# Rows of the first two expert tiles picked by a 0/1 matmul in a fused vision-tower kernel

**Trace summary.** The page is one execution under the profiler, slowest core; times in us unless marked ns, Lnnn a source line. Parts: engine busy times, 40 slices in busy tenths (PEclk is TensorE's granted clock), DMA queues, the critical chain, the costliest instruction groups (busy, mean ns, idle before and its releaser), DMA issues.

```text
span 214.1 us, 2877 instructions
## 1 busy us (share of the span) xinstructions
PE 163.6 (76%) x934; PEld 132.9 (62%) x934; DVE 103.6 (48%) x304; ACT 48.4 (23%) x90; POOL 84.0 (39%) x203
## 2 busy tenths in 40 slices
PE   0999998977998872762207899999999999999100
PEld 0677764444555441562103799999999999999000
DVE  1109897699889949456800042322222223301385
ACT  0453343433311120233000222222221222221000
POOL 1699600000000013101775787878877323322111
PEclk9999999999999996555556999999999999999855
DMA  6992299999991000000222900000012100001412
GB/s 200 334 412 83 59 279 297 297 267 287 282 349 50 0 0 2 0 0 0 100 98 77 312 31 3 0 0 3 2 38 77 55 18 21 18 18 40 148 40 85
DMA packets 13632, 23.47 MB, mean 110 GB/s; under 512 B 1531, under 2 KB 10000, under 8 KB 13490
## 3 DMA queue, kind: packets, MB, share of 16 engines
q1 hardware_dynamic: 10862, 18.74, 28.4%
q0 software_dynamic: 1248, 2.76, 3.8%
q10 hardware_dynamic: 1508, 1.80, 2.6%
HBM read 17.98 MB, written 5.31 MB: 109 GB/s over the span
## 4 chain that ended last, share of the span: by engine, by line
PE 68%; DVE 11%; DMA 7%; POOL 5%; issue 5%; ACT 1%; POOLq 0%; DVEq 0%; ACTq 0%
PE ps L998 20%; PE ps L1008 15%; PE ps L845 8%; PE ps L853 7%; PE ps L854 5%; PE ps L899 5%; POOL slot_rows L405 4%; PE ps L833 3%; DMA w1t_s<-in_w1t 2%; DVE stats L642 2%; DVE conv L596 2%; DMA diag_s<-slot_results 2%; DVE conv L608 1%; POOL rstd L393 1%; DMA slot_rows<-sent,slots 1%
## 5 line engine op out<-in xcount | busy, mean ns | idle before, releaser
L998 PE MATMUL ps<-conv 128*128 128x128 f32 x384 | 45.7, 276 | 1.2 <-ACT conv L526 0.9
L998 PEld LDWEIGHTS ps<-conv 128*128 128x128 f32 x384 | 44.8, 192 | 1.9 <-ACT conv L526 1.4
L596 DVE SCALAR_TENSOR_TENSOR conv<-conv,vecs 128x240 f32<-128x240 f32 (+1 forms) x94 | 35.7, 443 | 7.9 <-ACT conv L463 7.4
L1008 PE MATMUL ps<-w_s,conv 128*128 x192 | 33.7, 326 | 0.0
L393 POOL TENSOR_TENSOR rstd<-var,neghalf 128x2 f32<-128x2 f32 (+1 forms) x6 | 4.9, 813 | 70.6 <-DVE var L648 70.6
L1008 PEld LDWEIGHTS ps<-w_s,conv 128*128 128x128 f32 x192 | 30.9, 190 | 0.0
L791 DVE COPY arena<-ps 128x192 f32<-128x192 f32 x16 | 5.7, 357 | 46.5 <-PE ps L1008 39.3
L413 POOL DMA_INDIRECT slot_results<-arena,home x16 | 17.5, 1091 | 25.5 <-DVE arena L791 23.2
L526 ACT COPY conv<-ps 128x256 f32<-128x256 f32 x16 | 6.0, 372 | 74.9 <-PE ps L989 74.9
L853 PE MATMUL ps<-conv,pw_s 128*128 128x288 f32 (+1 forms) x48 | 17.4, 445 | 5.5 <-DVE conv L608 3.8
L777 DVE COPY conv<-w_s 128x1536 f32 x16 | 15.6, 978 | 6.1 <-issue 6.0
(11 more groups left out here) (158 smaller groups left out, 188.5 us busy)
## 6 DMA issues: line engine op xcount, KB each, us to landing
w_s<-in_w SPq DMA_DIRECT2D x8, 576.0 KB, 14.8
w_s<-in_w SPq DMA_DIRECT2D x8, 384.0 KB
slot_rows<-zero SPq DMA_DIRECT2D x1, 2048.0 KB, 22.7
arena<-in_x SPq DMA_DIRECT2D x4, 432.0 KB, 9.5
w_s<-in_w SPq DMA_DIRECT2D x8, 192.0 KB
pw_s<-in_pw SPq DMA_DIRECT2D x1, 1152.0 KB, 11.4
arena<-slot_rows SPq DMA_DIRECT2D x1, 1024.0 KB, 8.0
w1t_s<-in_w1t ACTq DMA_DIRECT2D x1, 576.0 KB, 4.9
```

The source lines that it names most:

```text
L596: ins = nc.vector.scalar_tensor_tensor(out=o, in0=a, scalar=w, in1=o, op0=ALU.mult, op1=ALU.add)
L998: last = mm(p1_ps[i % 2][:, c * P:(c + 1) * P], w1_cur[:, i % 2, k * F + c * P:k * F + (c + 1) * P], xs[:, i % 2, k * P:(k + 1) * P], star ...
L1008: last = mm(y_ps[i % 2], hT[:, i % 2, k * P:(k + 1) * P], w2_flat[:, bass.ds(expert[i] * (FK * D) + k * D, D)], start=(k == 0), stop=(k == ...
```

**Starting point.**

- median of 3 runs: 216.5 us (216.4 to 216.51)
- the profiled execution: 215.94 us
- its span, first to last instruction: 214.1 us
- TensorE matmul busy: 163.6 us, 76% of the span
- VectorE, GpSimd, ScalarE busy: 103.6, 84.0, 48.4 us
- mean granted TensorE clock: 0.891 of full

**Computes.**

```python
# tokenizer: patch embedding, wavelet branch, three fused depthwise convolutions, layer norm
loc  = dwconv(gelu(conv(x, pl_w, pl_b, stride=16)), pl_dw, pl_pw, pl_pwb)
glob = conv(gelu(dwconv(gelu(conv(wavelet_packet(x), pg_w1, pg_b1)), ...)), pg_w2, pg_b2)
h = (1 - gate) * loc + gate * glob
h = relu(dwconv(h, f1...)); h = relu(dwconv(h, f2...)); h = dwconv(loc + h, f3...)
t = concat([cls, layernorm(h)])
# attention without keys in this size: a constant row is added; then a second norm
# feed-forward: each token goes to the best 2 of 8 experts
logits = x @ gate_w + gate_b
y = sum over the token's 2 experts e of weight[e] * (gelu(x @ w1[e] + b1[e]) @ w2[e] + b2[e])
# plus a spectral term: a recurrence over the 37 tokens of each image
```

**Patch.** The first two tiles (NEAR = 2) no longer get their rows from DRAM. VectorE compares the slot numbers with the numbers 0 to 127 (tile 0) and 128 to 255 (tile 1) and so makes a 0/1 matrix `oh` of token against slot, and TensorE multiplies `ht` by it, which gives the rows already transposed in `xg_ps`. The second use of a token is compared alone for tile 0; for tile 1 both uses are. All ten row writes to DRAM stay, and the home numbers of the two tiles are still read back, by a DMA of their own of 64 columns. The pieces read from `xd` begin at tile 2. The sixteen expert numbers are packed by VectorE in two words of eight octal digits; VectorE and TensorE load two registers each and take an expert from them by shift and mask. The combine instructions move ahead of the slots on VectorE; `part`, `wslot`, `ow`, `vseq` and `gm` move behind w1 of tiles 0 and 1. The three matmuls into an overwritten bank go. TensorE computes tiles 0 and 1 in full (the second product of tile 1 included) before it turns the rows of tile 2; ScalarE's order follows; VectorE's wait for the gathered rows and `home` moves from before the results of tile 0 to before those of tile 2.

```diff
@@ -141,6 +146,7 @@
         w2_flat = w2_s[:].rearrange("p e k d -> p (e k d)")
         xg = arena[:, 0:S * XW].rearrange("p (i c) -> p i c", i=S)
+        oh = arena[:, S * XW:S * XW + NEAR * NT * P].rearrange("p (i t s) -> p i t s", i=NEAR, t=NT)
         convf = conv[:].rearrange("p a t c -> p (a t c)")
         hT = convf[:, 0:2 * F].rearrange("p (r f) -> p r f", r=2)
         w1_cur = convf[:, 2 * F + 2 * XW:6 * F + 2 * XW].rearrange("p (r f) -> p r f", r=2)
@@ -245,7 +252,7 @@
         xg_ps = ps[:, 4, 0:XW]
         y_ps = (ps[:, 5, 0:D], ps[:, 6, 0:D])
         spec_ps = [ps[:, b, o:o + D] for b, o in ((7, 0), (7, D), (4, 0), (4, D), (0, 0))]
-        pieces = ((0, 1), (1, 2), (2, 4), (4, 8), (8, S))
+        pieces = ((NEAR, NEAR + 1), (NEAR + 1, NEAR + 2), (NEAR + 2, 8), (8, S))
         def group_cols(g, end):
@@ -286,6 +293,8 @@
             sp.wait_ge(d_sent, 16 * 2 * NT)
             for k, (a, b) in enumerate(pieces):
                 sp.dma_start(xg[:, a:b, :], xd[a * P:b * P, :].rearrange("(i p) c -> p i c", p=P)).then_inc(d_xg[k], 16)
+            sp.dma_start(xg[:, 0:NEAR, D:XW],
+                         xd[0:NEAR * P, D:XW].rearrange("(i p) c -> p i c", p=P)).then_inc(d_xg[len(pieces)], 16)
             sp.wait_ge(d_yd, 16 * S)
             for t in (0, 2, NT - 1):
                 load_y(nc.sync, t)
@@ -721,6 +738,13 @@
             nc.vector.tensor_tensor(lg[:], lg[:], sc[:, 0, :].unsqueeze(2).to_broadcast([P, NT, E]),
                                     ALU.subtract).then_inc(lg_max, 1)
+            dve.wait_ge(lg_exp, 1)
+            link(nc.vector.tensor_tensor(comb[:], pick[:], comb[:], ALU.mult))
+            link(nc.vector.tensor_reduce(sc[:, 1, :], comb[:], AX.X, ALU.add))
+            link(nc.vector.reciprocal(sc[:, 2, :], sc[:, 1, :]))
+            link(nc.vector.tensor_tensor(comb[:], comb[:], sc[:, 2, :].unsqueeze(2).to_broadcast([P, NT, E]), ALU.mult))
+            dve.wait_ge(padded, 6)
+            nc.vector.tensor_copy(combp[:, :, 64:64 + E], comb[:]).then_inc(comb_rdy, 1)
             dve.wait_ge(rank_mm, 1)
             link(nc.vector.tensor_tensor(
                 full_tiles[:].rearrange("p (a e k) -> p a e k", a=E, e=E),
@@ -734,19 +758,44 @@
             link(nc.vector.tensor_reduce(slot_sum[:], slot[:], AX.X, ALU.add))
             dve.wait_ge(slots_rdy, 1)
             nc.vector.tensor_tensor(slots[:, 1, :], slot_sum[:], slots[:, 0, :], ALU.subtract).then_inc(slots_rdy, 1)
+            dve.wait_ge(slots_rdy, 2)
+            link(nc.vector.tensor_tensor(slot_f[:], slots[:], route_s[:, R_OFF:R_OFF + NT].unsqueeze(1).to_broadcast(
+                [P, 2, NT]), ALU.add))
+            column = [route_s[:, R_COL + i * P:R_COL + (i + 1) * P] for i in range(NEAR)]
+            for t in range(NT):
+                nc.vector.tensor_scalar(oh[:, 0, t, :], column[0], slot_f[:, 1, t:t + 1], None,
+                                        ALU.is_equal).then_inc(near_rdy, 1)
+
             link(nc.vector.tensor_tensor(
                 tile_cmp[:], route_s[0:1, R_IOTA:R_IOTA + S * (E - 1)].rearrange("p (i e) -> p i e", i=S),
                 first[0:1, 1:E].unsqueeze(1).to_broadcast([1, S, E - 1]), ALU.is_ge))
             link(nc.vector.tensor_reduce(tile_f[:], tile_cmp[:], AX.X, ALU.add))
-            nc.vector.tensor_copy(tile_e[:], tile_f[:]).then_inc(tile_e_rdy, 1)
-
...
+            link(nc.vector.tensor_tensor(tile_f[:], tile_f[:], route_s[0:1, R_POW:R_POW + S], ALU.mult))
+            link(nc.vector.tensor_reduce(word_f[:], tile_f[:].rearrange("p (k i) -> p k i", k=2), AX.X, ALU.add))
+            nc.vector.tensor_copy(tile_e[:], word_f[:]).then_inc(tile_e_rdy, 1)
+
+            dve.wait_ge(d_w1, 16 * (2 * E + 1))
+            dve.wait_ge(tile_e_rdy, 1)
+            words = [nc.vector.value_load(tile_e[0:1, k:k + 1], min_val=0, max_val=E ** (S // 2) - 1) for k in range(2)]
+
+            def stage_w1(i):
+                expert = words[i // (S // 2)] >> (3 * (i % (S // 2))) & (E - 1)
+                if i >= 2:
+                    dve.wait_ge(p1_mm, i - 1)
+                nc.vector.tensor_copy(w1_cur[:, i % 2, :],
+                                      w1_flat[:, bass.ds(expert * (2 * F), 2 * F)]).then_inc(w1_cur_rdy, 1)
+
+            stage_w1(0)
+            for i in range(1, NEAR):
+                for t in range(NT):
+                    own(nc.vector.tensor_scalar(oh[:, i, t, :], column[i], slot_f[:, 1, t:t + 1], None, ALU.is_equal))
+                dve.wait_ge(v_done, n)
+                for t in range(NT):
+                    nc.vector.scalar_tensor_tensor(out=oh[:, i, t, :], in0=column[i], scalar=slot_f[:, 0, t:t + 1],
+                                                   in1=oh[:, i, t, :], op0=ALU.is_equal,
+                                                   op1=ALU.add).then_inc(near_rdy, 1)
+                stage_w1(i)
+
             dve.wait_ge(slots_rdy, 2)
             for c in range(2):
                 link(nc.vector.tensor_tensor(part[:, c, :, :], slot[:],
@@ -767,24 +816,14 @@
             dve.wait_ge(combt_mm, 1)
             nc.vector.tensor_copy(gm[:], combt_ps[:, 0:TOK]).then_inc(combt_rdy, 1)
-            dve.wait_ge(d_w1, 16 * (2 * E + 1))
-            dve.wait_ge(tile_e_rdy, 1)
-
-            def stage_w1(i):
-                expert = nc.vector.value_load(tile_e[0:1, i:i + 1], min_val=0, max_val=E - 1)
-                if i >= 2:
-                    dve.wait_ge(p1_mm, i - 1)
-                nc.vector.tensor_copy(w1_cur[:, i % 2, :],
-                                      w1_flat[:, bass.ds(expert * (2 * F), 2 * F)]).then_inc(w1_cur_rdy, 1)
-
-            stage_w1(0)
-            stage_w1(1)
-            for k in range(len(pieces)):
-                dve.wait_ge(d_xg[k], 16)
-            link(nc.vector.scalar_tensor_tensor(out=home_f[:], in0=xg[:, :, D + 1], scalar=0.0,
-                                                in1=route_s[:, R_SPARE:R_SPARE + S], op0=ALU.is_equal, op1=ALU.mult))
-            nc.vector.tensor_tensor(home[:], home_f[:], xg[:, :, D + 1], ALU.add).then_inc(home_rdy, 1)
             for i in range(S):
+                if i == NEAR:
+                    for k in range(len(pieces) + 1):
+                        dve.wait_ge(d_xg[k], 16)
+                    link(nc.vector.scalar_tensor_tensor(
+                        out=home_f[:], in0=xg[:, :, D + 1], scalar=0.0, in1=route_s[:, R_SPARE:R_SPARE + S],
+                        op0=ALU.is_equal, op1=ALU.mult))
+                    nc.vector.tensor_tensor(home[:], home_f[:], xg[:, :, D + 1], ALU.add).then_inc(home_rdy, 1)
                 if i + 2 < S:
                     stage_w1(i + 2)
                 dve.wait_ge(p2_mm, i + 1)
@@ -967,17 +1006,26 @@
                           skip_group_check=True)
             last.then_inc(rank_mm, 1)
+            def pick_rows(i):
+                pe.wait_ge(near_rdy, (i + 1) * NT)
+                if i:
+                    pe.wait_ge(xs_rdy, i)
+                for c in range(2):
+                    for t in range(NT):
+                        last = mm(xg_ps[:, c * P:(c + 1) * P], ht[:, t, c * P:(c + 1) * P], oh[:, i, t, :],
+                                  start=(t == 0), stop=(t == NT - 1))
+                last.then_inc(xg_mm, 1)
+
+            pe.wait_ge(padded, 6)
+            pe.wait_ge(ht_rdy, NT)
+            pick_rows(0)
             pe.wait_ge(comb_rdy, 1)
             for t in range(NT):
                 last = nc.tensor.transpose(combt_ps[:, t * P:(t + 1) * P], combp[:, t, :], id_s[:])
             last.then_inc(combt_mm, 1)
             pe.wait_ge(tile_e_rdy, 1)
-            expert = [nc.tensor.value_load(tile_e[0:1, i:i + 1], min_val=0, max_val=E - 1) for i in range(S)]
+            words = [nc.tensor.value_load(tile_e[0:1, k:k + 1], min_val=0, max_val=E ** (S // 2) - 1) for k in range(2)]
             pe.wait_ge(d_w2, 16 * E)
-            pe.wait_ge(combt_rdy, 1)
-
-            for k in range(3):
-                mm(p1_ps[1][:, 0:F // 2], id_s[:], w2_s[:, k, 0:2, :], start=True, stop=True)
             def turn_rows(i):
                 for k, (a, b) in enumerate(pieces):
@@ -1001,18 +1049,27 @@
                 last.then_inc(p1_mm, 1)
             def second_product(i):
+                expert = words[i // (S // 2)] >> (3 * (i % (S // 2))) & (E - 1)
+                if i == 0:
+                    pe.wait_ge(combt_rdy, 1)
                 pe.wait_ge(hT_rdy, i + 1)
                 if i >= 2:
                     pe.wait_ge(y_rdy, i - 1)
                 for k in range(FK):
                     last = mm(y_ps[i % 2], hT[:, i % 2, k * P:(k + 1) * P],
-                              w2_flat[:, bass.ds(expert[i] * (FK * D) + k * D, D)], start=(k == 0), stop=(k == FK - 1))
+                              w2_flat[:, bass.ds(expert * (FK * D) + k * D, D)], start=(k == 0), stop=(k == FK - 1))
                 last.then_inc(p2_mm, 1)
-            turn_rows(0)
             first_product(0)
-            turn_rows(1)
-            for i in range(S):
```

(46 more changed lines are left out.)

1 line of the change is left out of this document (removed).

**Estimate beforehand.** The rows' trip through DRAM was taken to bound the stage before 117.39 us. 9.94 us leaving, less a 1.67 us later start on tile 2, saves 8.27 us: median 208.2 us, range 206.5 to 212.0.

**Effect.** The kernel now needs 4.1% less time.

The changed kernel takes 207.64 us (median of 4, 207.44 to 207.81) against 216.45 before: ratio 0.9593, 95% interval 0.9577 to 0.961. The profiled execution takes 207.71 us, its span is 205.9. Forecast were 208.2 for the median and, for the profiled execution, 207.7 with a span of 205.8.

A forecast was written before the change was run, and what follows sets the result against it.

The forecast's parts named there:

- What leaves: Stretch behind 117.39 us: two of sixteen tiles at 4.84 us and a 0.26 us stall go, together 9.94 us.
- VectorE up to the first selection: After the slot numbers: moved combine instructions cost nothing, slot_f and five compares (1.1 us) let TensorE start at about 101.35.
- TensorE up to tile 2: Selections, transposes and products of tiles 0 and 1 from about 101.35; TensorE can start tile 2 at 119.06 us.
- Rival 1: TensorE's clock does not rise before the first product: 1.8 or 2.6 us later, 210.0 or 210.8 us; chance 0.18.
- Two register loads at nothing: TensorE's two register loads are covered by the ten picks and five transposes: taken as 0, bounds 0 and 1.2 us.
- rival 2: The loads leave TensorE idle for 1.2 us behind the transposes: 209.4 us; chance 0.12.
- The rows through DRAM: GpSimd's row writes, slowed 0.6 to 1.0 us by VectorE's work; first rows land near 118.2 us, before TensorE needs them.
- Rival 3: GpSimd is held for the whole of VectorE's operations; rows land at 120.6 us: 209.7, up to 210.1 us; chance 0.08.
- Register arithmetic: Shift and mask for each of 6 matmuls per second product, costed at nothing, with the rest of 0.325 us as cover.
- rival 4: Shift and mask run in step with each of 96 dynamic matmuls: at 0.25 us each, 16.8 us more, 225 us; chance 0.05.
- The tail: Stores, loads and the last norm behind the last result: 16.9 us, untouched by the change, moving as a block.

The follow-up runs named there:

- early-matmul kernel: Changed kernel plus five matmuls of 384 columns that feed nothing on TensorE, between the rank sums and the first selection: 207.73 us.
- second improved form: Changed kernel with w1 copies on ScalarE, three early matmuls, second selection in its own PSUM bank, VectorE's register loads behind tile 1's compares: 205.64 us.
- words only: Kernel before the change, with TensorE loading two packed words in place of sixteen expert numbers, all sixteen tiles still through DRAM: 217.30 us.

**Why the prediction was right.**

Counted from the start of the last slot instruction, the stretch was forecast at 97.36 - 8.27 = 89.09 us and measured at 88.74. That the span came out within 0.1 us of 205.8 is in part luck: this 0.35 us and the 0.38 lost ahead of the slot numbers cancel. By terms:

- **What leaves**: 2 x 4.84 and the stall of 0.26 us. Right: the period is unchanged and the stall is gone. It took more with it than its idle: the first product behind it took 2.92 us, and takes 2.68 where none stands (129.00).
- **VectorE up to the first selection**: 1.53 us forecast, 1.65 measured (101.85 - 100.20). The five compares took the 1.10 us taken for them; the moved combine instructions were hidden.
- **TensorE up to tile 2**: 19.24 us forecast, 19.36 measured. The clock rose 5.2 us after the picks began; the forecast took 5.3, the late end of its 104.8 to 106.7. That this end fitted was luck: with the same work ahead of it, the kernel with sixteen loads shows a granted clock of 0.82 from 104.35 to 104.55, 3.3 us after its picks began at 101.15, and its selection took 4.03 us. Little hung on it, as the rows would have been the bound 0.2 us earlier. The early-matmul kernel shows the selection at either level (2.39 against 4.61 us). Rival 1 fell. The Trainium skill's rule on transposes (TensorE: Matmul & The Clock Gate, "Part 4: PE-mode transpose") stays open: the clock rose while the transposes ran, behind 4.6 us of plain matmuls, with sixteen loads it rose during the selection, and no run here separates the two.
- **Two register loads at nothing**: right here, no idle stands between the transposes at 106.45 and the first product at 107.33, so rival 2 fell. The reason given was too wide. Loads are not covered as such: sixteen of them left 8.03 us of idle. That two are hidden by the work in flight fits the trace, but was not tried with other numbers.
- **The rows through DRAM**: this term was mis-sized. Forecast was 0.6 to 1.0 us, partly for the ten compares; measured were 1.58 us (17.05 against 15.47), and they went with the w1 copies (15.39 without these). The price of 0.3 us per copy came from the one issue at 106.34; in the changed kernel three copies lengthened issues of 0.96 us by 0.32, 0.69 and 0.81. So the rows came nearly as late as TensorE, and the time was right with less to spare than the text said: 0.9 us of slack was forecast; 117.25 plus the 2.1 of the landing (115.29 to 117.39 in the kernel before) is 119.35, an estimated 0.2 ahead of TensorE. The rule that a two-port operation on VectorE shuts GpSimd out (the Trainium skill, SBUF — State Buffer, "SBUF: two separate sides") agrees in kind with the 0.95 us f32 copies, beside which an issue of 0.96 us took 1.65 and 1.77. In size it does not fit every issue: the one at 104.92 in the kernel before, wholly beside two copies, took 1.11, and no run here shows what decides between the two. For the tensor_scalars among the compares little shows: beside five of them (1.05 us in all, second improved form) an issue took 1.07. Rival 3, which counted them in full, fell.
- **Register arithmetic**: second products stayed at 1.95 us; rival 4 fell.
- **The tail** moved as a block: 205.9 - 188.94 = 17.0 us, and 214.1 - 197.18 = 16.9 before.

The forecast's mechanism was tested from both sides: one tile fewer leaves TensorE waiting, one more makes it late, and moving either moment alone (TensorE by 0.58 us, the rows by 1.66) gains nothing. The words are a condition of the gain: with sixteen loads all of it is gone.

**What to carry to other kernels.**

When a chain of transfers and an idle engine stand beside each other, count both ends to the same moment: work may be moved into the gap until the engine is as late as the transfer, and one tile more already costs. Something that looks like waste in such a gap (sixteen register loads, three matmuls without a reader) may be what holds the clock up behind it; take it away only together with the work that fills its place. Copies on VectorE beside GpSimd's indirect writes delayed the transfer here by 1.67 us; ScalarE, which idled, took two of them (1.47 us each) and the time stayed.

**What the runs showed of the hardware that was not expected.**

- After a wait of 4.62 us (one near tile) and one of 7.57 us (words only) on TensorE the first product ran at half clock: 4.98 and 5.24 us in place of 2.94.
- Register loads: two on VectorE, with the shift and mask behind them, left 1.85 us of idle ahead of the first w1 copy at 104.59, more than the 0.4 to 0.7 each that was forecast; sixteen on TensorE left 8.03 us behind five transposes that were in flight.
- The sixteen matmuls at the very start took 7.07 us in one execution of the changed kernel and 5.66 in the other, and 6.51 in the kernel before: executions of one kernel differ by more than a microsecond there. The forecast's 5.3 us at half clock was worked out from the 6.51.
